# The high part of the first group's activations: made on ACT behind each affine step, instead of on DVE

## The chip, the core and the metric

The kernel runs on one core of a Trainium2 chip. The metric is the device time of one execution in microseconds (us); the median of the runs is compared. TensorE is called PE, VectorE DVE, ScalarE ACT, GpSimd POOL and SyncE SP, as in the profile. SP issues most of the DMAs, ACT some of them.

## What is computed

One transformer layer over 128 graphs of 64 nodes with 512 channels, 8 heads and a feed-forward width of 2048, all in float32:

```
nx = layernorm(x, ln1_g, ln1_b)
q, k, v = nx @ Wq + bq, nx @ Wk + bk, nx @ Wv + bv        # 8 heads of 64
scores = where(adj_mask, q k^T / 8, -1e9)
out = softmax(scores) v @ Wo + bo
x = x + out
nx = layernorm(x, ln2_g, ln2_b)
return x + gelu(nx @ W1 + b1) @ W2 + b2
```

## The kernel before

The 8192 tokens are worked on in NG = 16 groups of 512 (4 tiles of 128). A first phase does the attention of all groups, a second the feed-forward part. A weight or an activation that goes through PE is split in two: a high part, the value rounded to the type fp32r, and a low part, the value minus its high part. Each product is then three matmuls, high by low, low by high and high by high (split3, lines 154 to 156).

In the attention phase, the normalised activations of a group lie with channels on the partitions, in KC = 4 blocks of 128 channels by 512 tokens. Block k is made in three steps. ACT's affine step (line 520) multiplies and adds the layernorm's scale and bias and writes z1T[:, k]; a copy into fp32r writes nxT_hi[:, k]; DVE's subtraction (line 748) writes nxT_lo[:, k]. For every group but the first, ACT makes the copy (nx_hi, line 527). For group 0 it is DVE, inside nx_lo (line 746). For groups 0 and 1 the affine step reads PE's transposes out of PSUM (the tiles lin), for the others it works in SBUF.

Each engine runs its own program in order, and semaphores join them. This is how the start goes, before the loop over groups:

- SP loads x of group 0 and then Wq, Wk and Wv; Wo follows once wq's low half is made, since it lands in the same buffer.
- DVE normalises group 0, makes half of wq_lo (line 700), then the high and low parts of group 0's four blocks, then wv_lo; after that it takes up the layernorm of group 1, wo_lo, and the four v tiles.
- POOL makes the other half of wq_lo (line 465), then wk_lo (line 465, after ACT's wk_hi), zeroes kT of the second parity (line 461) and probT twice (line 474), and serves group 1's layernorm with the power in rstd (line 412).
- ACT makes wq_hi (line 509), the four affine steps, wk_hi, wv_hi, and then takes q out of PSUM as PE delivers it (line 531); it issues five small DMAs between wk_hi and wv_hi.
- PE transposes group 0, and then runs 12 units, each of 4 blocks by 3 matmuls of 128x512: the four q units, the four k units, the four v units. Only the first unit waits for the blocks one by one (nx_split). A unit of k needs wk_lo, one of v needs wv_lo. Then come the transposes of group 1 (line 1011), and the bodies of the groups.

The steady part of the attention phase is ordered by a list of PE work that is written out by hand (ORDER); the other engines' bodies follow it.

Of the kernel before, what the change touches and what calls it, by code (L numbers as in the profile page):

```python
# [44 lines left out]
KC = HID // P  # L45
# [8 lines left out]
UNITS = 3 * KC  # L54
# [71 lines left out]
def bank_of(g, kind, n):  # L126
    return ring_place(g, kind, n)[0]


def wait(eng, sem, value):  # L130

    if not isinstance(value, int) or value > 0:
        eng.wait_ge(sem, value)


def is_first(g):
    return isinstance(g, int) and g == 0
# [21 lines left out]
def adj_layer(nc, x_dram, adj, ln1_g, ln1_b, ln2_g, ln2_b, wq, bq, wk, bk, wv, bv, wo, bo, w1, b1, w2, b2, out_dram):  # L159
# [7 lines left out]
    with ctx:  # L167
# [3 lines left out]
        def sem(name):  # L171
            return ctx.enter_context(nc.semaphore(name))
# [18 lines left out]
        with ExitStack() as phase:  # L191
            sb = placer(phase)
            wqkv_hi, wqkv_lo = ([sb(f"w{c}_{s}", [P, KC, HID], F32R) for c in "qkv"] for s in ("hi", "lo"))
            nxT_hi = sb("nxT_hi", [P, KC, GT], F32R)
            nxT_lo = sb("nxT_lo", [P, KC, GT], F32R)
            z1T = sb("z1T", [P, KC, GT])
# [73 lines left out]
        nx_done, nx_hi_done, nx_split = sem("nx_done"), sem("nx_hi_done"), sem("nx_split")  # L270
        u_done, q_done, k_done, v_done = sem("u_done"), sem("q_done"), sem("k_done"), sem("v_done")
# [33 lines left out]
        def _(sp):  # L305
# [46 lines left out]
            def load_piece(n):  # L352

                wait(sp, piece_lo, n - RAW + 1)
                to, source, _, _ = piece_views(n)
                sp.dma_start(to, source).then_inc(raw_loaded[n % RAW], 16)
# [46 lines left out]
        def _(pool):  # L403
# [45 lines left out]
            def split_lo(n):  # L449

                pool.wait_ge(piece_hi, n + 1)
                source, _, hi, lo = piece_views(n)
                pool.tensor_tensor(lo, source, hi.bitcast(F32), ALU.subtract).then_inc(piece_lo, 1)  # L453
# [47 lines left out]
        def _(act):  # L501
# [5 lines left out]
            def weight_hi(i):  # L507
                act.wait_ge(w_loaded[i], 16)
                act.activation(w_hi[i][:, :, :], raw_w[i], ACT.Copy).then_inc(w_hi_done[i], 1)

            def affine(g, k):

                source = z1T[:, k]
                if isinstance(g, int) and g < 2:
                    source = lin[bank_of(g - 2, "T", k)][:, :]
                    act.wait_ge(t_done, KC * g + k + 1)
                    wait(act, nx_split, KC * (g - 1) + k + 1)
                else:
                    act.wait_ge(z_transposed, g - 1)
                act.activation(z1T[:, k], source, ACT.Identity, scale=cols[:, 0, k:k + 1],  # L520
                               bias=cols[:, 1, k:k + 1]).then_inc(nx_done, 1)

            def nx_hi(g, k):

                act.wait_ge(nx_done, KC * g + k + 1)
                act.wait_ge(u_done, UNITS * g)
                act.activation(nxT_hi[:, k], z1T[:, k], ACT.Copy).then_inc(nx_hi_done, 1)

            def take_q(g, par, m, bank):
# [34 lines left out]
            def body(g, par):  # L564
                def unit(j):
                    if "U" in kinds_of(g):
                        take = take_q if j % 3 == 0 else take_k
                        take(g + 1, 1 - par, j // 3, bank_of(g, "U", j))
                unit(0)
                exponent(g, 0)  # L570
                unit(1)
                exponent(g, 1)
                take_probT(g, 0)
                unit(3)
                exponent(g, 2)
                att_hi(g, 0)
                unit(4)
                take_probT(g, 1)
                exponent(g, 3)
                unit(6)  # L580
                att_hi(g, 1)
                take_probT(g, 2)
                unit(7)
                att_hi(g, 2)
                take_probT(g, 3)
                unit(9)
                att_hi(g, 3)
                unit(10)
                if "N" in kinds_of(g):
                    for k in range(KC):  # L590
                        affine(g + 2, k)
                    for k in range(KC):
                        nx_hi(g + 2, k)
# [66 lines left out]
            act.wait_ge(cols_loaded, 16 * 4)  # L660
            for k in range(KC):
                affine(0, k)
            weight_hi(1)
            act.dma_start(bv_all[:, :], bv.partition_broadcast(P)).then_inc(rows_loaded, 16)
            act.dma_start(bo_all[:, :], bo.partition_broadcast(P)).then_inc(rows_loaded, 16)
# [10 lines left out]
            for k in range(KC):  # L676
                affine(1, k)
                nx_hi(1, k)
# [18 lines left out]
        def _(dve):  # L697
# [43 lines left out]

            def nx_lo(g, k):

                if is_first(g):
                    dve.wait_ge(nx_done, KC * g + k + 1)
                    dve.tensor_copy(nxT_hi[:, k], z1T[:, k]).then_inc(nx_hi_done, 1)  # L746
                dve.wait_ge(nx_hi_done, KC * g + k + 1)
                dve.tensor_tensor(nxT_lo[:, k], z1T[:, k], nxT_hi[:, k].bitcast(F32),  # L748
                                  ALU.subtract).then_inc(nx_split, 1)
# [48 lines left out]
            def body(g, par):  # L798
# [44 lines left out]
                if ln:  # L843
                    for k in range(KC):
                        nx_lo(g + 2, k)
# [108 lines left out]
            for g in range(2):  # L954
                for t in range(TILES):
                    ln_stats(g, g, t)
                ln_var(g)
                for t in range(TILES):
                    ln_norm(g, g, t)
                if g == 0:  # L960
                    weight_lo(0, slice(0, KC // 2))
                    for k in range(KC):
                        nx_lo(0, k)
                    weight_lo(2, slice(0, KC))
# [4 lines left out]
            for k in range(KC):  # L969
                nx_lo(1, k)  # L970
# [226 lines left out]
```

## Time and profile before

| | us |
|---|---|
| three runs of the kernel | 2328.45, 2328.38, 2325.96 |
| median | 2328.38 |
| span of the profiled execution, first to last instruction | 2325.1 |
| PE busy | 2288.6 (98%) |
| DVE busy | 1200.6 (52%) |
| ACT busy | 792.8 (34%) |
| POOL busy | 291.7 (13%) |

The page gives the profiled execution by its span alone; the median of the runs is 3.3 us more than that span, and what lies around the span (launch and end) is in that difference. Times inside the trace count from the span's start. The granted clock is given as a share of full speed: 1.00 is 2.4 GHz for TensorE, 0.50 is 1.2 GHz.

### The profile page before, as it was taken

What the parts mean: (1) busy time and instruction counts of PE and PEld (TensorE: products, weight loads), DVE (VectorE), ACT (ScalarE), POOL (GpSimd) and SP (SyncE); (2) the same over time, 40 slices, a digit from 0 to 9 for tenths busy, and PEclk for the clock granted to TensorE, in tenths of its full rate; (3) what the DMA queues carried; (4) which work ended last, traced back from release to release, by engine and by line L of the source; (5) the groups of instructions that cost most, each with busy time, mean ns of one, the idle gap of its engine ahead of it and who ended that gap; (6) DMA issues with size and microseconds to landing.
All of it is one profiled execution on the core that took longest, in us unless ns stands there. A gap on an engine that the chain in (4) does not pass through costs nothing.

```text
span 2325.1 us, 30593 instructions
## 1 busy us (share of the span) xinstructions
PE 2288.6 (98%) x11568; PEld 1865.9 (80%) x11568; DVE 1200.6 (52%) x1975; ACT 792.8 (34%) x1298; POOL 291.7 (13%) x253
## 2 busy tenths in 40 slices
PE   6999999999999999999999999999999999999999
PEld 5787878788787877888888888888888888888887
DVE  5777777777777766434334334334334334334331
ACT  3444444444444444432222222222222222222222
POOL 3111111111111112620110110100100100100100
PEclk9999999999999999999999999999999999999999
DMA  4111121111111113311010010010010010010000
GB/s 137 51 56 56 60 70 66 55 55 55 55 55 60 41 47 104 127 37 37 1 37 26 11 37 23 15 37 21 16 37 20 18 37 19 19 37 19 19 19 19
DMA packets 67313, 99.29 MB, mean 43 GB/s; under 512 B 17680, under 2 KB 21776, under 8 KB 67216
## 3 DMA queue, kind: packets, MB, share of 16 engines
q1 hardware_dynamic: 61696, 97.27, 12.5%
q8 instruction: 83, 1.36, 0.3%
q10 hardware_dynamic: 5520, 0.55, 0.2%
q14 instruction: 14, 0.11, 0.0%
HBM read 64.25 MB, written 33.55 MB: 42 GB/s over the span
## 4 chain that ended last, share of the span: by engine, by line
PE 96%; DVE 2%; issue 1%; DMA 1%; ACT 0%; POOL 0%; SPq 0%; ACTq 0%; DVEq 0%
PE lin L154 11%; PE ps_out L154 10%; PE ps_out L156 10%; PE ps_out L155 10%; PE ps_h L155 10%; PE ps_h L154 10%; PE ps_h L156 10%; PE lin L155 10%; PE lin L156 10%; PE ps_scores L1042 3%; PE lin L1064 3%; PE ps_probT L1052 1%; DVE nxT_hi L746 1%; DMA raw<-in_L_gnn_W 0%; DMA x<-in_x 0%
## 5 line engine op out<-in xcount | busy, mean ns | idle before, releaser
L928 DVE TENSOR_TENSOR hT_lo<-hT,hT_hi 128x512 fp32r<-128x512 f32 x256 | 181.4, 709 | 856.8 <-ACT hT_hi L648 856.8
L638 ACT ACTIVATE hT<-ps_h,b_cols 128x512 f32<-128x512 f32 x256 | 176.6, 690 | 978.6 <-PE ps_h L156 978.6
L155 PE MATMUL ps_h<-mlp_nxT_lo,w_hi 128*128 128x512 f32 x1024 | 399.6, 390 | 4.9 <-issue 4.9
L154 PE MATMUL ps_h<-mlp_nxT_hi,w_lo 128*128 128x512 f32 x1024 | 399.1, 390 | 0.1
L154 PE MATMUL ps_out<-w_hi,hT_lo 128*128 128x512 f32 x1024 | 398.9, 390 | 0.3 <-POOL w_lo L453 0.3
L156 PE MATMUL ps_h<-mlp_nxT_hi,w_hi 128*128 128x512 f32 x1024 | 398.8, 389 | 0.0
L156 PE MATMUL ps_out<-w_hi,hT_hi 128*128 128x512 f32 x1024 | 398.8, 389 | 0.0
L155 PE MATMUL ps_out<-w_lo,hT_hi 128*128 128x512 f32 x1024 | 398.7, 389 | 0.0
L155 PEld LDWEIGHTS ps_h<-mlp_nxT_lo,w_hi 128*128 128x128 f32 x1024 | 192.2, 188 | 46.9 <-issue 7.4
L154 PEld LDWEIGHTS ps_h<-mlp_nxT_hi,w_lo 128*128 128x128 f32 x1024 | 192.1, 188 | 40.9 <-issue 1.0
L154 PEld LDWEIGHTS ps_out<-w_hi,hT_lo 128*128 128x128 f32 x1024 | 192.3, 188 | 40.4 <-issue 0.7
L156 PEld LDWEIGHTS ps_h<-mlp_nxT_hi,w_hi 128*128 128x128 f32 x1024 | 192.3, 188 | 40.0
L155 PEld LDWEIGHTS ps_out<-w_lo,hT_hi 128*128 128x128 f32 x1024 | 192.2, 188 | 39.9
L156 PEld LDWEIGHTS ps_out<-w_hi,hT_hi 128*128 128x128 f32 x1024 | 192.2, 188 | 39.8
L421 POOL TENSOR_TENSOR xres<-xres,bo_all 128x512 f32<-128x512 f32 x64 | 85.0, 1338 | 720.6 <-DMA xres<-in_x 720.6
L729 DVE STREAM_TRANSPOSE z2T<-zn 32x512 f32<-32x512 f32 x240 | 168.7, 703 | 4.9
L648 ACT ACTIVATE hT_hi<-hT 128x512 fp32r<-128x512 f32 x256 | 162.0, 633 | 13.6 <-DVE xres L796 3.3
L729 DVE STREAM_TRANSPOSE z1T<-x 32x512 f32<-32x512 f32 x224 | 157.3, 702 | 3.6
L442 POOL TENSOR_TENSOR rstd<-var_eps,minus_half 128x4 f32<-128x4 f32 x16 | 16.3, 1017 | 1007.8 <-DVE var_eps L894 1007.8
L154 PE MATMUL lin<-nxT_hi,wq_lo 128*128 128x512 f32 x256 | 106.2, 415 | 12.8 <-DVE nxT_lo L748 12.7
L538 ACT ACTIVATE kT<-lin,cols 64x512 f32<-64x512 f32 x128 | 87.6, 685 | 83.9 <-PE lin L156 82.3
L554 ACT ACTIVATE probT<-ps_probT 64x256 f32<-64x256 f32 x256 | 97.0, 379 | 49.3 <-PE ps_probT L1052 44.2
(90 smaller groups left out, 3223.8 us busy)
## 6 DMA issues: line engine op xcount, KB each, us to landing
xres<-in_x SPq DMA_DIRECT2D x64, 256.0 KB, 2.8
x_scratch<-xres SPq DMA_DIRECT2D x64, 256.0 KB, 2.0
x<-x_scratch SPq DMA_DIRECT2D x16, 1024.0 KB, 5.6
out<-x SPq DMA_DIRECT2D x64, 256.0 KB, 2.3
x<-in_x SPq DMA_DIRECT2D x15, 1024.0 KB, 5.9
raw<-in_L_gnn_W SPq DMA_DIRECT2D x16, 512.0 KB, 3.4
x<-in_x SPq DMA_DIRECT2D x4, 256.0 KB, 4.2
qT<-in_L_gnn_Wq SPq DMA_DIRECT2D x1, 1024.0 KB, 7.9
```

Source lines behind the costliest of these rows:

```text
L154: pe.matmul(out, lhs[1], rhs[0], start=first, stop=False)
L155: pe.matmul(out, lhs[0], rhs[1], start=False, stop=False)
L156: return pe.matmul(out, lhs[0], rhs[0], start=False, stop=last)
L421: pool.tensor_tensor(xres[:, t % 2], xres[:, t % 2], bo_all[:, :], ALU.add).then_inc(xres_biased, 1)
L538: act.activation(kT[par][rows, :, m, :, h, :], lin[bank][rows, :].rearrange("p (t a n) -> p t a n", a=2, n=NODES), ACT.Identity, bias=cols ...
L554: act.activation(probT[a * NODES:(a + 1) * NODES, t % 2, :, h, a, :], ps_probT[h * NODES:(h + 1) * NODES, t % 2, :, a * NODES:(a + 1) * NO ...
L638: act.activation(hT[:, m % 2], ps_h[m % 2][:, :], ACT.Gelu, bias=b1_cols[:, m:m + 1]).then_inc(gelu_done, 1)
L648: act.activation(hT_hi[:, m % HR], hT[:, m % 2], ACT.Copy).then_inc(h_hi_done, 1)
L729: return dve.transpose(to[channels, :, :].rearrange("p k (t n) -> p t k n", n=P)[:, :, :, tokens], source[tokens, :, :].rearrange("p t (k ...
L928: dve.tensor_tensor(hT_lo[:, m % HR], hT[:, m % 2], hT_hi[:, m % HR].bitcast(F32), ALU.subtract).then_inc(h_split, 1)
L1042: mm = pe.matmul(ps_scores[a * NODES:(a + 1) * NODES, t % 2, 2 * m:2 * m + 2, :], qT[par][:, m, t * P + a * NODES:t * P + (a + 1) * NODES] ...
L1064: mm = pe.matmul(bank[rows, (h // 2) * P:(h // 2 + 1) * P], v[par][:, t, h * HD:(h + 1) * HD], probT[:, t % 2, h // 2, h % 2, :, :], start ...
```

## The change

DVE's copy is taken out of nx_lo, and ACT calls nx_hi(0, k) behind each affine(0, k). The wait in nx_hi for the units of the group before (u_done) goes through the helper wait, which leaves a wait for zero out; for the other groups it stays.

```
@@ nx_hi (ACT)
                 act.wait_ge(nx_done, KC * g + k + 1)
-                act.wait_ge(u_done, UNITS * g)
+                wait(act, u_done, UNITS * g)
                 act.activation(nxT_hi[:, k], z1T[:, k], ACT.Copy).then_inc(nx_hi_done, 1)
@@ start of ACT's program
             for k in range(KC):
                 affine(0, k)
+                nx_hi(0, k)
             weight_hi(1)
@@ nx_lo (DVE)
-                if is_first(g):
-                    dve.wait_ge(nx_done, KC * g + k + 1)
-                    dve.tensor_copy(nxT_hi[:, k], z1T[:, k]).then_inc(nx_hi_done, 1)
                 dve.wait_ge(nx_hi_done, KC * g + k + 1)
                 dve.tensor_tensor(nxT_lo[:, k], z1T[:, k], nxT_hi[:, k].bitcast(F32),
                                   ALU.subtract).then_inc(nx_split, 1)
```

On ACT, at the start of its program, between wq_hi and wk_hi (the weights' high parts); lin0 to lin3 are the four banks that PE's transposes fill, and a + marks what is new:

```order
 L509 ACTIVATE wq_hi<-qT1 128x2048
 L520 ACTIVATE z1T<-lin0,cols 128x512
+L527 ACTIVATE nxT_hi<-z1T 128x512
 L520 ACTIVATE z1T<-lin1,cols 128x512
+L527 ACTIVATE nxT_hi<-z1T 128x512
 L520 ACTIVATE z1T<-lin2,cols 128x512
+L527 ACTIVATE nxT_hi<-z1T 128x512
 L520 ACTIVATE z1T<-lin3,cols 128x512
+L527 ACTIVATE nxT_hi<-z1T 128x512
 L509 ACTIVATE wk_hi<-v1 128x2048
```

Four copies now stand on ACT ahead of wk_hi, of the five DMAs and of wv_hi, and each waits for the affine step before it.

On DVE, at the same place of the program, before the change (the pair of the last two rows stands there four times):

```order
L700 TENSOR_TENSOR wq_lo<-qT,wq_hi 128x1024 [waits wq_hi_done]
L746 CAST nxT_hi<-z1T 128x512 [waits nx_done]
L748 TENSOR_TENSOR nxT_lo<-z1T,nxT_hi 128x512 [waits nx_hi_done]
```

and after it:

```order
L701 TENSOR_TENSOR wq_lo<-qT,wq_hi 128x1024 [waits wq_hi_done]
L746 TENSOR_TENSOR nxT_lo<-z1T,nxT_hi 128x512 [waits nx_hi_done] x4
L701 TENSOR_TENSOR wv_lo<-softmax,wv_hi 128x2048 [waits wv_hi_done]
```

The four CASTs are gone from DVE, and the subtractions now wait for ACT. The orders of PE and POOL are the same as before.

## Rows read from the trace of the kernel before

**Rows 1.** Busy time by stretch: us, then each engine's busy time, PEclk, DMA share, GB/s.

```profile
20.70:29.73 9.03, 0.01 (x1) 0.01 (x1) 8.99 (x3) 0.00 (x0) 7.96 (x4) 0.65 0.70 191
33.83:62.39 28.56, 28.56 (x128) 23.60 (x128) 7.89 (x14) 9.35 (x12) 1.95 (x3) 1.00 0.00 1
...
80.00:500.00 420.00, 420.00 (x2581) 336.00 (x2580) 317.91 (x525) 181.54 (x333) 60.93 (x69) 1.00 0.17 56
```

**Rows 2.** The chain that ended last, 13 to 35 us: start, us, what.

```profile
13.84 0.79 ACT z1T L520
14.65 1.55 DVE nxT_hi L746
...
19.04 9.91 DVE nxT_hi L746
...
29.73 0.80 PE lin L154
...
33.51 0.32 PE lin L156
33.83 0.23 PE lin L154
```

**Rows 3.** Timeline of DVE, 14 to 32 us: start, us, engine, line, operation.

```profile
14.65 1.54 DVE L746 CAST nxT_hi<-z1T 128x512 fp32r<-128x512 f32 x1 [0.95 <-ACT z1T L520]
...
16.83 0.42 DVE L746 CAST nxT_hi<-z1T 128x512 fp32r<-128x512 f32 x1
...
18.96 9.99 DVE L746 CAST nxT_hi<-z1T 128x512 fp32r<-128x512 f32 x1
```

**Rows 4.** Timeline of POOL, 12 to 29 us.

```profile
12.53 3.38 POOL L465 TENSOR_TENSOR wq_lo<-qT,wq_hi 128x1024 fp32r<-128x1024 f32 x1 [2.52 <-ACT wq_hi L509]
18.50 4.93 POOL L465 TENSOR_TENSOR wk_lo<-v,wk_hi 128x2048 fp32r<-128x2048 f32 x1 [2.60 <-ACT wk_hi L509]
23.38 3.50 POOL L461 MEMSET kT<- 128x4096 f32 x1
26.83 1.84 POOL L474 MEMSET probT<- 128x1024 f32 x2
```

**Rows 5.** Timeline of ACT, 16 to 24 us.

```profile
16.51 1.92 ACT L509 ACTIVATE wk_hi<-v 128x2048 fp32r<-128x2048 f32 x1
18.31 1.92 ACT L509 ACTIVATE wv_hi<-softmax 128x2048 fp32r<-128x2048 f32 x1
```

**Rows 6.** The chain again, 62 to 70 us: the same three steps for group 1.

```profile
62.39 0.45 PE lin L1011 x4
...
62.87 0.79 ACT z1T L520
...
67.67 0.64 ACT nxT_hi L527
...
68.33 0.70 DVE nxT_lo L748
...
69.08 0.50 PE lin L154
```

**Rows 7.** Timeline of PE, 17 to 20 us.

```profile
17.06 0.76 PE L154 MATMUL lin<-nxT_hi,wq_lo 128*128 128x512 f32 x1 [2.68 <-DVE nxT_lo L748]
...
19.76 0.47 PE L154 MATMUL lin<-nxT_hi,wq_lo 128*128 128x512 f32 x1
```

**Rows 8.** Timeline of DVE, 29 to 65 us.

```profile
29.59 2.28 DVE L700 TENSOR_TENSOR wv_lo<-softmax,wv_hi 128x2048 fp32r<-128x2048 f32 x1
...
31.79 2.46 DVE L709 BATCH_NORM_STATS2 stats<-x 128x6 f32<-128x512 f32 x4
...
36.00 2.54 DVE L722 TENSOR_SCALAR x<-x,moments,rstd 128x512 f32<-128x512 f32 x4 [1.13 <-POOL rstd L412]
...
64.34 0.69 DVE L748 TENSOR_TENSOR nxT_lo<-z1T,nxT_hi 128x512 fp32r<-128x512 f32 x1 [1.22 <-ACT nxT_hi L527]
```

**Rows 9.** From the page, its costliest groups: line, operation, busy us, mean ns.

```profile
L421 POOL TENSOR_TENSOR xres<-xres,bo_all 128x512 f32<-128x512 f32 x64 | 85.0, 1338 | 720.6 <-DMA xres<-in_x 720.6
```

More of the change, by code:

```diff
@@ L525, in nx_hi @@
                 act.wait_ge(nx_done, KC * g + k + 1)
-                act.wait_ge(u_done, UNITS * g)
+                wait(act, u_done, UNITS * g)
                 act.activation(nxT_hi[:, k], z1T[:, k], ACT.Copy).then_inc(nx_hi_done, 1)
@@ L662, in _ @@
                 affine(0, k)
+                nx_hi(0, k)
             weight_hi(1)
@@ L742, in nx_lo @@
             def nx_lo(g, k):
-                if is_first(g):
-                    dve.wait_ge(nx_done, KC * g + k + 1)
-                    dve.tensor_copy(nxT_hi[:, k], z1T[:, k]).then_inc(nx_hi_done, 1)
                 dve.wait_ge(nx_hi_done, KC * g + k + 1)
```

## The prediction

> **What bounds the kernel now.** I read the page's busy shares first: PE is busy for 2288.6 of 2325.1 us. A change outside PE's own work can therefore win only what is left where PE stands still, so the next view is the busy time by stretch, cut where PE pauses. From 80 to 500 us, PE is busy for all 420.00 us [rows 1]; nothing is to be won there. From 20.70 to 29.73 us it is busy for 0.01 us [rows 1]. The chain that ended last says what it waits for. After the transposes of group 0 the chain goes to ACT's first affine step at 13.84, to DVE's copy into nxT_hi, and then it stays 9.91 us in one single copy, from 19.04 to 28.95 [rows 2]. DVE's timeline has the four copies: two of them at 0.42 us, the first at 1.54 us and the fourth at 9.99 us (three of them in [rows 3]). The same operation on the same shape takes 0.42 us, so the fourth does not work for 9.6 us, it waits. POOL's timeline says for what: POOL has no gap from 18.50 to 28.67, with wk_lo, kT and probT one behind the other, and the fourth copy ends 0.28 us later; the first copy (14.65 to 16.19) ends 0.28 us after wq_lo (15.91) [rows 3, 4]. The two undisturbed copies ran while POOL did nothing (15.91 to 18.50). So the copy waits as long as POOL works. ACT does not: wv_hi takes 1.92 us beside POOL's wk_lo, and wk_hi takes 1.92 us as well, all of it with POOL idle [rows 4, 5].
>
> **Part 1: the path to the first unit's last block.** PE's first unit can end only after the fourth block. Before, its matmul starts at 29.73 [rows 2]. After the change, ACT runs affine and copy in turn. This same pattern stands in the trace, for group 1, in the same shapes and also out of PSUM: from the first affine step's start at 62.87 over four pairs, the fourth subtraction at 68.33 and the matmul at 69.08, 6.21 us [rows 6]. The start of ACT's first affine step stays at 13.84, since nothing ahead of it changes. So the matmul of the fourth block comes at 13.84 + 6.21 = **20.05**, which is 29.73 - 20.05 = **9.68 us earlier**. This path has a guard: POOL's next operation, wk_lo, cannot begin before wk_hi, and wk_hi stands on ACT behind the fourth copy. The fourth subtraction (19.30 to 19.99) thus meets an idle POOL.
>
> **Part 2: TensorE's clock.** The pause costs more than itself. PE's granted clock in it is 0.65 on average [rows 1], and when PE resumes, nine matmuls take from 29.73 to 33.83, 4.10 us [rows 2]. The 126 that follow up to the transposes (11 units of 12, and 3, less the 9) take 28.56 us, 0.227 each [rows 1]; nine at that pace take 2.04. If the clock does not fall a second time, **2.06 us** go as well. The first climb stays: at 17.06 PE starts at the slow pace (that level is 1.2 GHz by its distance of about 0.43 us between matmuls, against 0.227 at 2.4 GHz) and is fast from 19.76 on, 2.7 us later [rows 7]; the second time it took 3.8 us (29.73 to 33.51, rows 2). After the change the first matmul comes at 16.05 if the first subtraction (issued at 13.84 + 64.34 - 62.87 = 15.31, rows 6 and 8, 0.69 us long) runs freely, or at 16.65 if it waits for POOL's wq_lo to end at 15.91 [rows 4]. The second is nearer: POOL's own wq_lo, beside which DVE made the other half of the same subtraction, took 3.38 us, 0.92 longer than half of wk_lo [rows 4]. Nine matmuls at the slow pace take 3.84 us. So PE is through the first three blocks at 19.9 to 20.5 even if the clock has not risen by then, and by 16.65 + 2.7 to 3.8 = 19.4 to 20.5 it has. The fourth block then starts at 20.05 to 20.5; I take a loss of **0.2 us**. PE has nearly no pause from 16.65 on, as one block at the slow pace takes 1.28 us and blocks come 1.33 us apart. If the clock should see this as too little and rise only later, it costs up to the whole 2.06.
>
> The Trainium skill bears on the first subtraction. Its page "SBUF — State Buffer", section "Who interferes with whom", says that a DVE operation with two inputs in SBUF and a GpSimd operation that reads SBUF exclude each other, and that the later one waits for the whole of the earlier. By it the first subtraction waits to 15.91, and the first matmul comes at 16.65; without it, at 16.05. The sum would differ by 0.2 to 0.4 us at most. The same section says that a copy in DVE's two-port mode excludes any GpSimd operation, and that ACT waits on nobody; with that the rows on the copies and on wv_hi agree.
>
> **Part 3: what is moved back on ACT.** wk_hi comes after the fourth copy. The copy ends at 13.84 + (68.31 - 62.87) = 19.28, with 68.31 = 67.67 + 0.64 [rows 6], so wk_hi runs from 19.2 to 21.1 instead of 16.51 to 18.43. Each of these is 2.7 us later:
> - POOL's wk_lo: 21.2 to 26.1, at 4.93 us [rows 4]. PE's first k unit needs it after 3 + 36 matmuls from 20.05: 20.05 + 39 x 0.227 = 28.9. Cover: 2.8 us, so **0**. If the cover were gone, each us over 28.9 would be one us on the path.
> - The five DMAs behind wk_hi. They carry bv, bo and later columns; the first user is DVE's v tile, after PE's first v unit at about 28.9 + 60 x 0.227 = 42.5. Nobody waits: **0**. SP's queue has nothing moved; its next issue (Wo) hangs on wq_lo at 15.91, as before.
> - wv_hi: 21.1 to 23.0. DVE's wv_lo, 2.28 us [rows 8], may wait for POOL: to 26.1, or, if it is kept out as the copy was, until POOL's run ends at 26.1 + 3.45 + 1.84 = 31.4, so it ends at 33.7 at the latest. The first v unit starts at 28.9 + 48 x 0.227 = 39.8: **0**.
> - q's take-out on ACT: free at 23.0, and PE needs a bank back only for the first k unit at 28.9: **0**.
> - Group 1's layernorm on DVE starts behind wv_lo. Statistics, power and four normalisations took from 31.79 to 38.54 before [rows 8], with POOL in it; even behind the late wv_lo it ends at about 41, and PE's transposes of group 1 come at about 28.9 + 96 x 0.227 = 50.7: **0**.
>
> From there to the end PE is the bound, and each later wait hangs on its order, so the whole shift should reach the end. **Sum: 9.68 + 2.06 - 0.2 = 11.5 us.** The span falls from 2325.1 to 2313.6. With the 3.3 us between span and median, the time is 2328.4 - 11.5 = **2316.9 us**. Bounds of the sum by rows are 9.7 (none of the clock's term) and 11.7.
>
> **Rivals.**
> 1. The forecast: a gain of 9.7 to 11.7. Chance 0.88. Within it, the case in which the clock's term stays away gives 2318.7.
> 2. A part comes back at wk_lo. It decides if wk_lo ends after 28.9. For it: it is the next work that PE needs and it moves back by 2.7 us. Against: it would have to take over 7.7 us instead of 4.93, and DVE's wv_lo, the only thing with which it could collide, is issued at 23.0, after it; had wv_lo gone first, its 2.28 us would still be inside the cover. If POOL were held as long as the copy was held (9.6 us), wk_lo would end at 35.7, 6.8 late: 2323.7, just more than 0.2% under the median. Chance 0.04, half of it with so much lost that no difference can be told.
> 3. The change moves the stall and does not remove it: the subtraction, with POOL at work, takes the copy's place and waits through wk_lo and the two memsets. Time 2328, or a few tenths less. For: the copy's length came from POOL, and the subtraction works on the same tiles. Against: the guard in part 1, POOL has nothing to do from 15.91 to 21.2. Chance 0.03.
> 4. Slower than before. The groups' bodies run with another distance to POOL and DMA, and in each body one DVE operation of the path gets behind a POOL operation, as the copy did here. The largest one in the bodies is the bias at 1.34 us [rows 9]; once in each of 15 groups that is 20 us: 2337. It decides from 16.2 / 15 = 1.1 us in each group, since that eats the gain and 0.2% more. Against: PE has no idle time in 420 us, DVE only works 318 us of them [rows 1], and the bodies start from PE's semaphores, not from the clock. Chance 0.05.
>
> The Trainium skill would give the copy a shorter stall than the trace: by the same section of "SBUF — State Buffer" the later one waits for the first to finish, which is wk_lo at 23.4, and the copy would be done at 23.9. The trace has it waiting on through three memsets, and the measurement decides. This matters for rival 2 and wv_lo alone, and there I took the longer wait.
>
> **How the numbers follow.** About 0.2% (4.7 us) is what a measurement of this kernel can tell from no change. Faster: 0.88 + 0.02 = 0.90; same: 0.02 + 0.03 = 0.05; slower: 0.05. The range takes the forecast's bounds, 2316.7 to 2318.7, and the spread of the runs, 2.5 us, on both sides: 2314.0 to 2321.0. That leaves out rivals 2 to 4, and something of the forecast.
>
> **What the profile after would show.** Right: no copy of 9.99 us on DVE; four copies of about 0.63 us on ACT; PE's first 128x512 matmul at 16.1 to 16.7 and no pause over 1 us before the transposes of group 1, which end at about 51.1 instead of 62.84; the granted clock not at 0.50 after 21 us; wk_hi from 19.2; wk_lo ending before 28.9. Wrong: PE pausing at its first k unit (rival 2), a subtraction of several us (rival 3), PE idle between 80 and 500 us (rival 4), matmuls 0.43 us apart after 21 us (the clock's term).

## The result

The changed kernel takes 2315.72 us (median of 4 runs, 2314.95 to 2317.91) against 2327.17 us (4 runs, 2325.74 to 2328.45): the ratio is 0.9951, with a 95% interval of 0.9937 to 0.9965. That is 11.45 us, or 0.49%, faster; 11.5 us, a time of 2316.9 and a range of 2314.0 to 2321.0 were forecast. The profiled execution has a span of 2313.6 us, 11.5 less than before, and took 2315.43 us in all, so 1.8 us lie around the span; if the same holds before, the rest of the 3.3 us between span and median there is scatter of the runs.

DVE's timeline after, at the place of [rows 3]. Columns as there: start, us, engine, line, operation, and in brackets the idle time ahead and who ended it.

```profile
15.81 1.17 DVE L746 TENSOR_TENSOR nxT_lo<-z1T,nxT_hi 128x512 fp32r<-128x512 f32 x1 [1.58 <-ACT nxT_hi L527]
17.14 0.69 DVE L746 TENSOR_TENSOR nxT_lo<-z1T,nxT_hi 128x512 fp32r<-128x512 f32 x1 [0.16 <-ACT nxT_hi L527]
...
19.80 0.69 DVE L746 TENSOR_TENSOR nxT_lo<-z1T,nxT_hi 128x512 fp32r<-128x512 f32 x1 [0.64 <-ACT nxT_hi L527]
23.85 4.57 DVE L701 TENSOR_TENSOR wv_lo<-softmax,wv_hi 128x2048 fp32r<-128x2048 f32 x1 [3.36 <-ACT wv_hi L509]
```

POOL's, which answers to [rows 4]:

```profile
13.05 3.38 POOL L465 TENSOR_TENSOR wq_lo<-qT,wq_hi 128x1024 fp32r<-128x1024 f32 x1 [2.54 <-ACT wq_hi L509]
21.65 4.62 POOL L465 TENSOR_TENSOR wk_lo<-v,wk_hi 128x2048 fp32r<-128x2048 f32 x1 [5.22 <-ACT wk_hi L509]
26.20 3.53 POOL L461 MEMSET kT<- 128x4096 f32 x1
29.66 1.86 POOL L474 MEMSET probT<- 128x1024 f32 x2
```

ACT's first affine step and its last copy, and PE's first matmuls, from their timelines:

```profile
14.34 0.78 ACT L520 ACTIVATE z1T<-lin,cols 128x512 f32<-128x512 f32 x1 [1.37 <-PE lin L1153]
...
19.14 0.63 ACT L527 ACTIVATE nxT_hi<-z1T 128x512 fp32r<-128x512 f32 x1
...
19.68 1.90 ACT L509 ACTIVATE wk_hi<-v 128x2048 fp32r<-128x2048 f32 x1
```

```profile
17.13 0.77 PE L154 MATMUL lin<-nxT_hi,wq_lo 128*128 128x512 f32 x1 [2.25 <-DVE nxT_lo L746]
...
20.26 0.44 PE L155 MATMUL lin<-nxT_lo,wq_hi 128*128 128x512 f32 x1
20.53 0.39 PE L156 MATMUL lin<-nxT_hi,wq_hi 128*128 128x512 f32 x1
20.76 0.40 PE L154 MATMUL lin<-nxT_hi,wq_lo 128*128 128x512 f32 x1
...
29.61 0.39 PE L154 MATMUL lin<-nxT_hi,wk_lo 128*128 128x512 f32 x1
```

And the stretch in which PE stood still before [rows 1], with the same columns:

```profile
20.70:29.73 9.03, 9.03 (x41) 7.47 (x41) 5.88 (x4) 4.72 (x5) 8.08 (x3) 1.00 0.74 195
```

The copy of 9.99 us is gone, PE is busy for all of 9.03 us, and its granted clock is 1.00 in them. In this execution x of group 0 was ready 0.50 us later (first affine step at 14.34, not 13.84), so what follows is best counted from that step. Counted so, the fourth block's first matmul came at 15.89 us before (29.73) and comes at 6.42 now (20.76): **9.47 us**. The way from there to group 1's transposes took 32.66 us before and takes 30.78 now (their step in the chain starts at 62.39 and at 51.54): **1.88 us**. Together 11.35.

### The profile page after: what moved, and what is told of

Same layout as the page of the kernel before. It is cut to its first block, busy times and chain, and to the rows that moved or that the text cites. A ratio compares the mean times of both kernels' runs of the same rounds, so it can differ in the third digit from the quotient of the medians.

```text
span 2313.6 us, 30593 instructions
## 1 busy us (share of the span) xinstructions
PE 2286.4 (99%) x11568; PEld 1864.1 (81%) x11568; DVE 1193.1 (52%) x1971; ACT 795.0 (34%) x1302; POOL 289.8 (13%) x253
## 3 DMA queue, kind: packets, MB, share of 16 engines
q1 hardware_dynamic: 61696, 97.27, 12.5%
## 4 chain that ended last, share of the span: by engine, by line
PE 97%; DVE 1%; DMA 1%; issue 1%; ACT 0%; POOL 0%; SPq 0%; ACTq 0%; DVEq 0%
PE lin L154 11%; PE ps_out L154 10%; PE ps_out L155 10%; PE ps_out L156 10%; PE ps_h L155 10%; PE lin L155 10%; PE lin L156 10%; PE ps_h L154 10%; PE ps_h L156 10%; PE ps_scores L1040 3%; PE lin L1062 3%; PE ps_probT L1050 1%; DMA raw<-in_L_gnn_W 0%; DMA x<-in_x 0%; POOL w_lo L453 0%
```

## The experiments

All were run beside the kernel before, whose median was 2326.5 on the chip of the first four, 2328.0 for the next two and 2327.6 for the last four. "T" is the start of PE's transposes of group 1, which ends the part in question; "feed-forward" is the time from the first transposes of the second phase to the end of the span; fetches are the packets of the profile's instruction queue q8. T, like every start in a trace, counts from the span's start, and the first affine step, from which all of this hangs, came at anything from 12.5 us (e8) to 15.0 us (e10): two values of T are compared only after that step is taken off. The ratios are those of the comparison as a whole and not quotients of the two medians, from which they differ by up to 0.001 (e1: 0.9957, the medians give 0.9947), so a gain in us read from medians is good to about 2 us.

| kernel | median us | ratio (95%) | T | T to feed-forward | feed-forward | fetches |
|---|---|---|---|---|---|---|
| before | 2327.2 | | 62.2 | 848.4 | 1414.5 | 83 |
| after | 2315.7 | 0.9951 (0.9937 to 0.9965) | 51.4 | 848.3 | 1413.9 | 83 |
| e1_pool_waits | 2314.1 | 0.9957 (0.9944 to 0.9971) | 51.5 | 848.4 | 1412.1 | 83 |
| e2_zeros_later | 2320.9 | 0.9979 (0.9970 to 0.9988) | 56.9 | 848.2 | 1413.1 | 83 |
| e3_pe_filler | 2315.8 | 0.9962 (0.9948 to 0.9976) | 60.4 | 847.5 | 1408.2 | 29 |
| e4_wk_hi_between | 2321.2 | 0.9979 (0.9970 to 0.9988) | 56.4 | 848.0 | 1414.7 | 83 |
| e5_only_last | 2316.4 | 0.9963 (0.9950 to 0.9975) | 51.3 | 848.4 | 1413.1 | 83 |
| e6_t_early | 2312.4 | 0.9942 (0.9928 to 0.9955) | (moved) | | 1415.2 | 83 |
| e7_start_filler | 2319.5 | 0.9962 (0.9949 to 0.9976) | 62.6 | 848.3 | 1407.4 | 29 |
| e8_after_filler | 2309.3 | 0.9921 (0.9908 to 0.9935) | 50.8 | 847.7 | 1405.3 | 29 |
| e9_t_early_filler | 2308.9 | 0.9919 (0.9905 to 0.9933) | (moved) | | 1407.0 | 29 |
| e10_after_filler18 | 2309.1 | 0.9919 (0.9906 to 0.9933) | 53.1 | 847.5 | 1407.7 | 29 |

### Is it POOL, or is it the copy's place on DVE?

The kernel before, with one wait:

```
             pool: weight_lo(0, second half)
+            pool.wait_ge(nx_hi_done, KC)
             pool: weight_lo(1, ...)          # wk_lo
```

> The kernel before with one wait added: POOL begins wk_lo only when the fourth copy is done; the copies stay on DVE. Theory (the fourth copy was long because POOL worked without a gap beside it, and ACT as such brings nothing): all copies but the first take 0.42 us, the fourth subtraction ends at about 20.1, PE's first pause goes, and the time is that of the change, 2315 to 2317 us. wk_lo ends at about 24. Rival (a copy on DVE is slow there for another reason, DMA traffic or ACT beside it, and ACT is the cure): the copy stays near 10 us and the time near 2327.

The median is 2314.1 us, 12.4 less than its kernel before and 0.9 under the range expected. DVE's timeline has the fourth copy at 0.42 us, on DVE as before:

```profile
18.95 0.42 DVE L747 CAST nxT_hi<-z1T 128x512 fp32r<-128x512 f32 x1
19.40 0.69 DVE L749 TENSOR_TENSOR nxT_lo<-z1T,nxT_hi 128x512 fp32r<-128x512 f32 x1
20.02 6.70 DVE L701 TENSOR_TENSOR wv_lo<-softmax,wv_hi 128x2048 fp32r<-128x2048 f32 x1
```

So the gain is that of keeping POOL's run away from the copy; that ACT does the copy is one way to get it. The rival falls: ACT's wv_hi and the DMAs ran beside the copy here too. wk_lo ends at 24.6, and wv_lo is the one that waits now (6.70 us for 2.28 of work), where nobody needs it.

### How long does the copy wait?

The kernel before, with POOL's two zeroings put behind group 1's rstd:

```
             pool: weight_lo(1, ...)
-            zero_kT(1)
-            pool.memset(probT[:, par], 0.0)   # twice
             rstd_of(1)
+            zero_kT(1)
+            pool.memset(probT[:, par], 0.0)   # twice
```

> The kernel before with POOL's zeroing of kT (second parity) and of probT moved behind group 1's rstd; wk_lo stays where it is. Theory (the copy waits until POOL's unbroken run of work ends): the run now ends with wk_lo at 23.4, the copy ends at about 23.7 in place of 28.95, PE resumes at about 24.5, 5.2 us earlier, and if the clock does not fall in the shorter pause another 2 us go: 2320 to 2322 us. Rival (only wk_lo, which reads SBUF, held the copy, and something else delayed it after 23.4): the copy's end does not move and the time stays near 2327.

Median 2320.9 us. POOL, then DVE:

```profile
18.38 4.71 POOL L465 TENSOR_TENSOR wk_lo<-v,wk_hi 128x2048 fp32r<-128x2048 f32 x1 [2.81 <-ACT wk_hi L509]
```

```profile
18.62 4.75 DVE L746 CAST nxT_hi<-z1T 128x512 fp32r<-128x512 f32 x1
```

The copy ends 0.28 us after the last POOL operation of the unbroken run, as before, but the run is shorter by the zeroings, 5.3 us. T comes 43.2 us after the first affine step (13.71) instead of 48.4: 5.2 us. The clock's 2 us were not saved: nine matmuls ran 0.43 us apart behind the shorter pause too, from 24.15 to 28.36 in the chain. But PE's timeline has the slow pace already ahead of it:

```profile
17.03 0.40 PE L155 MATMUL lin<-nxT_lo,wq_hi 128*128 128x512 f32 x1
...
19.35 0.63 PE L155 MATMUL lin<-nxT_lo,wq_hi 128*128 128x512 f32 x1
...
24.15 0.79 PE L154 MATMUL lin<-nxT_hi,wq_lo 128*128 128x512 f32 x1 [3.75 <-DVE nxT_lo L748]
```

A matmul of 0.40 us is one at the fast pace, one of 0.63 at the slow. In this execution the granted clock went from 1.00 to 0.50 at about 18.2 us, within the first unit and before the pause of 3.75 us, so this run does not tell whether such a pause alone brings it down.

### The subtraction against POOL: the guard taken off

The changed kernel, with wk_hi ahead of the third block on ACT:

```
             for k in range(KC):
+                if k == 2:
+                    weight_hi(1)
                 affine(0, k)
                 nx_hi(0, k)
-            weight_hi(1)
```

> The changed kernel with wk_hi moved on ACT to between the second and the third block, so that POOL's wk_lo runs while DVE's third and fourth subtraction (two inputs in SBUF) are due: the guard of the prediction's part 1 is off. Theory (such a subtraction is shut out by a POOL operation that reads SBUF, and let in when that ends, memsets or not): the third subtraction, due at about 19.8, starts only when wk_lo ends at about 23.1, the fourth block reaches PE at about 24.5 instead of 20.8, and with the clock the time is 2319.5 to 2322.5. Rival 1 (subtractions are never shut out): only wk_hi's 1.9 us stand in the way, less what PE was late: 2317. Rival 2 (it is held through the memsets, as the copy was): 2325 to 2327.

Median 2321.2 us. POOL, then DVE:

```profile
18.14 4.51 POOL L465 TENSOR_TENSOR wk_lo<-v,wk_hi 128x2048 fp32r<-128x2048 f32 x1 [2.47 <-ACT wk_hi L509]
22.59 3.51 POOL L461 MEMSET kT<- 128x4096 f32 x1
```

```profile
19.42 4.38 DVE L747 TENSOR_TENSOR nxT_lo<-z1T,nxT_hi 128x512 fp32r<-128x512 f32 x2 [2.43 <-ACT nxT_hi L527]
```

The third subtraction is held to wk_lo's end at 22.65 and then runs, with the fourth behind it, while POOL zeroes kT: two of 0.69 end at 23.80. So a subtraction is shut out by wk_lo and not by a zeroing; a copy is shut out by both. T is 42.9 us behind the first affine step (13.49) instead of 37.0: 5.8 us. Of these, 4.8 are the fourth block, whose first matmul came at 24.70, 11.2 us behind that step instead of 6.4, and 1.0 are matmuls still at the slow pace behind it: the granted clock stood at 0.50 from 16.7 to 26.9 us, so it had fallen ahead of this kernel's pause (19.0 to 23.25). Not all of the 4.8 is the exclusion; the third block was also copied later, with wk_hi's 1.9 us ahead of it on ACT, and then waited 3.2 us (19.42 to 22.65). The order on ACT (copies first, wk_hi after) is thus worth more than 5 us of the change's 11.5, without which a stall would have come back at the subtraction.

### One copy alone

The kernel before, with only the fourth copy on ACT, behind the four affine steps, on a semaphore of its own:

```
             for k in range(KC):
                 affine(0, k)
+            nx_hi(0, KC - 1)
             weight_hi(1)
@@ nx_lo (DVE): the copy stays for k < KC - 1
```

> The kernel before with only the fourth copy moved to ACT, behind the four affine steps; the first three stay on DVE. Here wk_hi follows on ACT 0.5 us later and not 2.7, and POOL's wk_lo and DVE's fourth subtraction come due within 0.1 us of each other, at about 19.0. Theory: if the subtraction gets in first, the fourth block reaches PE at about 19.8 and the time is 2315 to 2316.5; if wk_lo does, the subtraction waits its 4.6 us, PE resumes at about 24.4, and the time is 2320 to 2322. Either way no time above 2323. Rival (all four copies are needed on ACT): 2325 or more.

Median 2316.4 us, T at 51.3, 37.8 us behind the first affine step (13.48) where the changed kernel has 37.0: within the scatter, one copy moved brings what four bring. But here it is a race between POOL's wk_lo and the subtraction. In the profiled execution (2314.6 us) the subtraction won, and wk_lo (issued at 18.81) took 5.17 us, 0.6 more than its 4.51 to 4.62 after the change, in e4 and in e7. Two of the six runs took 2320.1 and 2323.3 us, which is about where the lost race was expected, the second just over the 2323 that was to be the ceiling; they have no trace, so it stays open that they lost it.

### The clock's term, and what came with it

The kernel before, with 36 matmuls in PE's pause:

```
                     if j == 0:
+                        if is_first(g) and c == KC - 1:
+                            for _ in range(36):
+                                pe.matmul(ps_scores[:, 0], w_hi[0][:, 0, 0:P], nxT_hi[:, 0, :])
                         pe.wait_ge(nx_split, KC * g + c + 1)
```

> The kernel before with 36 matmuls added on PE in its pause ahead of the fourth block of the first unit (results unused, into a bank that is free then): at 0.227 us each 8.2 us of the 9.0. Theory (nine matmuls at the slow pace behind the pause are the clock's doing, worth 2.06 us): PE resumes at 29.7 as before, at once at the fast pace, and the time falls by 2 us, to about 2325. Rival (the slow pace there is no matter of the pause): nine slow matmuls remain, 2327, or a little more if the added ones run over.

The median was 2315.8 us, a gain of 10.7 by the medians (about 9 by the ratio) where 2 were expected. The part in question behaved as expected. From its chain:

```profile
20.94 8.97 PE ps_scores L1023 x36
29.91 0.23 PE lin L154
```

The first matmul after the filler takes 0.23 us at once, and the granted clock shows no fall. From 29.91 to the transposes of group 1 the chain takes 30.61 us (to 60.52), against 32.66 (29.73 to 62.39) before. That settles the clock's term: 2.05 us. (The filler ran over: the fourth block was ready at 29.42.) The other 7 to 9 us are not in this part. By the table, the feed-forward phase is 6.3 us shorter and the stretch ahead of it 0.9, far from the pause. The waits of PE tell where. After the change (and before it: 4.9 us in 6 places) PE has gaps in the feed-forward phase that nobody released:

```profile
PE ps_h L155 <- issue: 4.2, 6, 1.1
```

```profile
1350.79 0.50 PE L155 MATMUL ps_h<-mlp_nxT_lo,w_hi 128*128 128x512 f32 x1 [1.12 <-issue]
1526.38 0.50 PE L155 MATMUL ps_h<-mlp_nxT_lo,w_hi 128*128 128x512 f32 x1 [1.09 <-issue]
```

The first row is us in total, times, and the longest; the two others are PE's timeline. The gaps stand 175 us apart, which is one pass of the loop of two groups, six turns in all. With the filler there is no such row in this phase. The second sign is the instruction queue, in the changed kernel and in the one with the filler (packets, MB, share):

```profile
q8 instruction: 83, 1.36, 0.2%
```

```profile
q8 instruction: 29, 0.48, 0.1%
```

With the filler there were 54 fetches of 16 KB fewer, nine for each of the six turns; in its trace there is none from 1168 to 2239 us. Before, four of a turn's nine follow each other within 11 us (first turn: 1177 to 1188), and the gap stands among them (it ends at 1186.81). That q8 is PE's queue is read from this, and from its count, which changed in no run that left PE's program alone. The filler had moved all of PE's code behind it by 72 instructions (a load and a matmul each). New theory: where the loop lies in the pieces in which PE's instructions are fetched decides if its body stays loaded over a turn. The next runs test it.

> The kernel before with 36 transposes of the identity added at the very start of PE's program, in its first 10 us of waiting (results unused); the pause from 20.7 to 29.7 stays as it is. It shifts PE's code by the same 72 instructions as the filler in the pause did. Theory (that kernel's gain of about 10 us was 2 us of clock and 6 to 8 us of code position: PE's gaps without a releaser at the turns of the feed-forward loop and the fetches of instructions behind them were gone): the same gaps and 54 of the 83 fetches are gone here too, and the time falls by 6 to 7 us, to 2320 to 2321.5. Rival (the filler in the pause was worth it all, by the clock): 2327 here.

```
             pe.wait_ge(ident_done, 1)
+            for _ in range(36):
+                pe.transpose(ps_probT[:, 0, 0, :], ident[:, :], ident[:, :])
```

With these 36 transposes at PE's start, far from the pause, the kernel before takes 2319.5 us, a little under what was expected: T where it was (62.6), 29 fetches, no gap at the turns, feed-forward at 1407.4. So the code's position is worth 7.1 us in the phase itself (1414.5 less 1407.4) and 8.2 by the medians, and the filler in the pause had only added its 2 to them. This run also shows the two kinds of exclusion next to each other, as its second subtraction was late enough to meet wk_lo. DVE, then POOL:

```profile
17.91 4.90 DVE L748 TENSOR_TENSOR nxT_lo<-z1T,nxT_hi 128x512 fp32r<-128x512 f32 x1
22.73 5.04 DVE L746 CAST nxT_hi<-z1T 128x512 fp32r<-128x512 f32 x1
27.81 0.69 DVE L748 TENSOR_TENSOR nxT_lo<-z1T,nxT_hi 128x512 fp32r<-128x512 f32 x1
28.42 0.42 DVE L746 CAST nxT_hi<-z1T 128x512 fp32r<-128x512 f32 x1
```

```profile
17.70 4.57 POOL L465 TENSOR_TENSOR wk_lo<-v,wk_hi 128x2048 fp32r<-128x2048 f32 x1 [1.17 <-ACT wk_hi L509]
22.20 3.51 POOL L461 MEMSET kT<- 128x4096 f32 x1
25.65 1.84 POOL L474 MEMSET probT<- 128x1024 f32 x2
```

The subtraction waits for wk_lo alone (it ends 0.54 us after it), the third copy for all zeroings (0.28 us after 27.49), and the fourth copy, which comes when POOL is done, takes 0.42.

> The changed kernel with the same 36 transposes at PE's start. Theory (the change and the code position add up): 2309 to 2310.5, and PE's first unit runs at the fast pace from its beginning, since PE worked shortly before, worth at most 0.4 us. Rival (the changed kernel already has what the code position can give): 2315.5.

The change and the code's position add up: 2309.3 us, 29 fetches, T at 50.8. The guess on the first unit was wrong: its first matmuls were 0.43 us apart all the same, after transposes that were now fast (10.72 to 12.75). In between PE stands still for 3.91 us until 16.66, and the granted clock goes from 1.00 to 0.50 at about 16.1.

> The changed kernel with 18 transposes at PE's start in place of 36, so 36 instructions more ahead of the loops. Theory (what counts is where the loop body lies in the pieces of 16 KB in which the instructions are fetched, 256 instructions of 64 bytes): the outcome is all or nothing, either 2315.5 with 83 fetches or 2309 to 2310.5 with 29. Rival (each instruction of shift, or each matmul ahead, helps a little): about 2312.5.

Half the filler does the same: 2309.1 us with 29 fetches, and the rival's 2312.5 falls. Over the three positions tried (0, 36 and 72 instructions more) it is all or nothing, as the theory has it; how few instructions would do, and whether more would bring the fetches back, was not tried. T is at 53.1 in this trace for two reasons: its first affine step came at 14.95, and its clock rose late. PE's timeline:

```profile
17.77 0.77 PE L154 MATMUL lin<-nxT_hi,wq_lo 128*128 128x512 f32 x1 [2.28 <-DVE nxT_lo L746]
...
23.03 0.48 PE L154 MATMUL lin<-nxT_hi,wq_lo 128*128 128x512 f32 x1
```

Twelve matmuls ran at the slow pace, over 5.3 us; the granted clock was 0.50 from 9.6 to 23.2 us. From the first affine step to T it is 38.1 us, 1.1 more than after the change.

### Group 1's transposes earlier

The changed kernel, with PE's transposes of group 1 ahead of the four v units, and ACT's affine steps for it ahead of its copies:

```
-        return [("U", j) for j in FIRST_UNITS if g == -1] + [("T", k) for k in range(KC)]
+        units = [("U", j) for j in FIRST_UNITS if g == -1]
+        return units[:2 * KC] + [("T", k) for k in range(KC)] + units[2 * KC:]
...
             for k in range(KC):
                 affine(1, k)
+            for k in range(KC):
                 nx_hi(1, k)
```

> The changed kernel, with group 1's transposes on PE moved ahead of group 0's four v units, and on ACT group 1's four affine steps ahead of its four copies. Theory: in the kernels before and after, PE waits about 1 us or more for group 1's blocks, which come 1.33 us apart; here they come 0.7 us apart and the affine steps are hidden, against which the transposes (1.8 us) no longer fill the pause. PE's first unit of group 1 ends about 1.3 us earlier than in the changed kernel: 2314 to 2315. Rival (the bound there is PE's own work): the same as the changed kernel.

Median 2312.4 us, against 2315.7 for the change in its own comparison; the intervals of the two ratios overlap, so the medians do not decide. 2314 to 2315 was expected, so it came out lower than the theory too. The part in question can be read from the traces. PE's waits between group 1's blocks are gone (0.30, 0.37 and 0.35 us in the changed kernel), but it now waits 0.57 us for the first block and 0.17 us in the transposes. From the 16th matmul of group 0, by which both run fast, to the first matmul of group 1's second unit it is 36.46 us (22.04 to 58.50) against 36.89 (22.13 to 59.02): 0.4 us less, and not the 1.3 expected. Together with the filler:

> The changed kernel with group 1's transposes ahead of the v units and the 36 transposes at PE's start together. If all three add up: 2305.5 to 2307.5. Rival (one takes the other's place): 2309 or more.

2308.9 us, where 2309.1 and 2309.3 came without the earlier transposes; 2305.5 to 2307.5 was not met. The traces of e8 and then e9, in which the clock rose alike, say the same as e6's: from the fourth block of group 0 to the first matmul of group 1's second unit it is 38.28 us and 37.81.

```profile
20.14 0.40 PE L154 MATMUL lin<-nxT_hi,wq_lo 128*128 128x512 f32 x1
58.42 0.39 PE L154 MATMUL lin<-nxT_hi,wk_lo 128*128 128x512 f32 x1
```

```profile
20.19 0.40 PE L155 MATMUL lin<-nxT_hi,wq_lo 128*128 128x512 f32 x1
58.00 0.39 PE L155 MATMUL lin<-nxT_hi,wk_lo 128*128 128x512 f32 x1
```

So the step is worth about 0.5 us, too little for medians that scatter by 2 us. The waits that went were the 1 us that the theory had; 0.7 us of new ones took most of it back. The best kernels here, 0.8% faster than before, are the change with either filler; the third step adds nothing that the medians can tell.

## Why the prediction was right

**What bounds the kernel.** It held in full: the copy waited for as long as POOL worked. Run e1 shows it from the one side (POOL held back, the copy at 0.42 us), e2 from the other (the run shortened, the copy's end moved with it).

**Part 1, 9.68 us.** Measured 9.47, with the 0.2 of part 2 in it. The pattern read from group 1 came out as it stands there: ACT's copies end at 14.34 + 5.43 = 19.77, the fourth subtraction at 20.49. The first subtraction was held by wq_lo as assumed: 1.17 us for 0.69 of work, ending 0.55 after wq_lo's 16.43. PE's first matmul is 2.79 us behind the first affine step (2.81 was forecast with 16.65). The guard held, and e4 shows the stall without it.

**Part 2, 2.06 less 0.2 us.** The clock did not fall again; the way to the transposes became 1.88 us shorter, and e3 gives 2.05 for the term by itself. The loss of 0.2 was about right too: the fourth block was ready at 20.5 and PE came to it at 20.76, because seven matmuls had run at the slow pace up to 20.26, 3.1 us after the first, inside the 2.7 to 3.8 that were taken from the trace. The two parts give 11.35 together, where 11.54 were forecast; how the missing 0.19 is shared between them cannot be said, since in the timeline a matmul in a row starts 0.16 us before the one ahead of it ends, and one behind a pause does not. That the climb stayed inside 2.7 to 3.8 us was not certain either: in e10 it took 5.3, and cost 1.1 more.

**Part 3, no cost.** wk_lo ended at 26.27 and the first k unit began at 29.61: 3.3 us of cover, 2.8 were forecast; wk_lo took 4.62 and not 4.93, with no DVE operation in progress when it began. wv_hi was 0.3 us late behind the five DMAs, which the forecast did not have; it cost nothing. wv_lo waited for wk_lo only and ended at 28.42, where the worst case had 33.7. I had carried the copy's long wait over to this subtraction, and had set the Trainium skill's "SBUF — State Buffer", section "Who interferes with whom", aside for it. For a subtraction with two inputs in SBUF the page is right to the letter, as e4 and e7 show as well: it contends with POOL's reads and not with a zeroing. For the copy the same section leaves out what the traces show: it was not let in between operations that POOL ran back to back, and waited for the whole run.

**The end.** The time before the transposes fell by 11.35 us counted from the first affine step; the start was 0.50 later, and the rest of the kernel 0.6 shorter by its own scatter (2262.1 from T on in the chain, 2262.7 before). That the span fell by 11.5 to the tenth is partly chance. The median fell by 11.45 where 11.5 were forecast, although the runs of either kernel spread over nearly 3 us: that closeness is luck. The rivals did not come: no pause at the first k unit, no long subtraction, and PE busy for 420.00 of 420.00 us from 80 to 500.

**Slips that changed nothing.** The bounds 2316.7 and 2318.7 with 2.5 us on both sides give 2314.2 to 2321.2, not 2314.0 to 2321.0. The 51.1 us for the end of group 1's transposes leaves out the loss of 0.2, and the 62.84 it is set against is the end of the first four of the sixteen; that point is at 51.99 now.

**What the prediction missed** is no term of the change: PE's gaps at the turns of the feed-forward loop stood in the trace of before, 4.9 us in 6 places without a releaser, and I passed them over.

## What to carry to other kernels

If one DVE operation takes many times its usual length, look at what POOL ran in that time: here a copy waited for a whole unbroken run, and one operation moved, or one wait on POOL's side, was worth that wait and the clock that TensorE lost in the pause. Put the operations that POOL can hold up ahead of whatever starts POOL's next one, on the same queue, so that the order is fixed and not raced for. And before a filler, an unrolled piece or any edit to PE's program is credited with a gain, count the packets of the instruction queue in both traces: the code's position alone moved this kernel by 6 to 8 us, more than half of what the change brought.

## What the runs showed that was not expected

- **Code position.** PE's instructions are fetched in packets of 16 KB. With the code where it was, each of the six turns of the feed-forward loop cost nine fetches (83 in all), mostly a gap of 0.3 to 1.2 us, and more that shows in no wait: the phase is 6.7 us shorter in the mean of the five traces with 36 or 72 instructions ahead (1405.3 to 1408.2) than in that of the seven others (1412.1 to 1415.2), while the gaps add up to 3.3 to 5.9. What makes up the difference is not shown, nor what it is in the code's position that decides.
- **The copy and the subtraction wait differently.** The copy: 9.99, 4.75 and 5.04 us, each time to 0.28 us after POOL's last operation in a row. The subtraction: 4.38 (for two), 4.57 (for one of 2.28) and 4.90 us, each time only to the end of the POOL operation that reads SBUF.
- **The clock of the first unit is not the same in all executions.** In the profiled ones of before and after, PE's first matmuls of 128x512 were slow and became fast after 2.7 and 3.1 us. In those of e1 and e2 the first ones were fast (the second took 0.49 and 0.40 us) and slow from about 17.5 to 18 us on, and in e1 the pace rose again only at 20.75. What PE did before was nearly the same in these four: 16 transposes, then a wait of 2.3 to 3.1 us. With the fourth block arriving at 20 us, this moved results by some tenths of a us and in e10 by 1.1; by estimate it could be the whole 2.06 if all nine slow matmuls fell behind that block. The pace has to be read from the distance of the matmuls here: the view's granted clock is 1.00 from 17.00 to 19.70 us in the traces of before and after, although they stand 0.43 us apart.
